# First layer's experts: every tile through all four experts, or rows sorted into slots by expert

## The edit

The preparation stores the normalised rows as they are, fills 67 slots of 128 rows (`xs0`) with zeros and stores the experts' norms turned. In the layer's stage two products and a chain of small DVE operations count, for each token and each chosen expert, the row of `xs0` that it gets; each expert's rows begin at a new slot. POOL scatters each tile's rows twice by indirect DMA. Each of 67 slots (2 x 32 + 4 - 1) goes through one expert, whose weights (1 MB) are fetched by the number in `expert`, and its output is stored to `ys0`. After the last slot, two rows per token are gathered and mixed. The SP queue, which followed DVE's order, gets an order of its own from the plan. In the first layer the experts may now run ahead of attention, up to its share divided by 0.86.

```diff
+        self.S0 = 2 * self.TILES + self.E0 - 1
@@ preparation
+            sp.wait_ge(zero_set, 1)
+            fill_slots(sp, d["xs0"], keep["zeros"], filled)
-                sp.dma_start(d["xnT0"].rearrange("k p t -> p k t")[:, :, bass.ds(it * TOK, TOK)],
-                             xnT[:].rearrange("p k t j -> p k (t j)")).then_inc(rows_stored, 16)
+                sp.dma_start(d["xn0"].rearrange("(n p) c -> p n c", p=P)[:, bass.ds(it * GT, GT), :], xn[:])\
+                    .then_inc(xn_stored, 16)
+            for e in range(S.E0):
+                sp.dma_start(d["lnT"][e], keep["ln"][:, e].rearrange("p n k -> p (n k)")).then_inc(ln_turned, 16)
+            sp.wait_ge(ln_turned, 16 * S.E0)
+                dve.wait_ge(xn_stored, 1 + 16 * it)
+    if pick is not None:
+        c.link(nc.vector.tensor_scalar(pick[:], big[1][:], 1.5, None, ALU.is_lt))
@@ the plan
+LATEST = {0: 0.86, 1: 1.0}
+def route_lanes(S, put, slots):
+    done = lambda name, n: [(name, n)] if n >= 0 else []
+    put("pe", "route", ("route", ()), 0.7, [], ("counted",))
+    put("dve", "route", ("route", ()), 9.0, [("counted",)], ("routed",))
+    for n in range(S.TILES):
+        put("sp", "row", ("row", (n,)), 0.6, done("scattered", n - ROWS_RING), ("row", n), lands=2.5)
+        put("pool", "scatter", ("scatter", (n,)), 2.6, [("routed",), ("row", n)], ("scattered", n), lands=2.5)
+    for n in range(slots):
+        put("sp", "fetch", ("fetch", (n,)), 3.0, [("routed",)] + done("out", n - WEIGHT_RING), ("fetch", n), lands=5.0)
+        put("sp", "slot", ("slot", (n,)), 0.6, [("scattered", S.TILES - 1)] + done("turn_x", n - SLOT_RING), ("slot", n), lands=2.5)
-    for n in range(S.TILES * S.E0):
+    for n in range(S.S0):
+        put("pe", "turn_x", ("turn_x", (n,)), 0.35, [("slot", n)] + done("hidden", n - 2), ("turn_x", n), frees=("x taken", n))
+        put("act", "x", ("turn_x", (n,)), 0.4, [("turn_x", n)] + done("hidden", n - 2), ("x taken", n))
-        put("dve", "out", ("out", (n,)), 0.48, [("out", n)] + (done("normed", t - GT) if e == 0 else []), ("added", n))
+        put("act", "out", ("out", (n,)), 0.4, [("out", n)] + done("slot stored", n - 2), ("slot taken", n))
+        put("sp", "store_slot", ("store_slot", (n,)), 0.5, [("slot taken", n)], ("slot stored", n), lands=2.5)
+def combine_lanes0(S, put):
+    for t in range(S.TILES):
+        put("pool", "gather", ("gather", (t,)), 2.6, [("slot stored", S.S0 - 1)] + done("mixed", t - 2), ("gathered", t), lands=2.5)
+        put("dve", "mix", ("mix", (t,)), 0.9, [("gathered", t)] + done("normed", t - GT), ("mixed", t))
+        put("dve", "out_stats", ("out_stats", (t,)), 0.85, [("mixed", t)] + done("normed", t - 1), ("varied", t))
+        put("pool", "out_rstd", ("out_rstd", (t,)), 0.6, [("varied", t)], ("out_rstd", t))
+        put("dve", "out_norm", ("out_norm", (t,)), 0.41, [("out_rstd", t)] + done("stored_ff", t - 1), ("normed", t))
+        put("pool", "gain", ("gain", (t,)), 1.5, [("normed", t)], ("gained", t))
+        put("sp", "store_ff", ("store_ff", (t,)), 0.5, [("gained", t)], ("stored_ff", t), lands=2.0)
-                limit = AHEAD + min(share(name) for name in ("scores", "peaks") if share(name) < 0.9999 or name == "scores")
+                limit = min(share(name) for name in ("scores", "peaks") if share(name) < 0.9999 or name == "scores")
+                limit = AHEAD + limit / LATEST[self.layer]
@@ the layer's stage, SP
-            for kind, args in plan.dve:
+            for kind, args in plan.sp:
...
+                    e = sp.value_load(route.expert[0:1, n:n + 1], min_val=0, max_val=S.E0 - 1)
+                    sp.dma_start(w1[ring][:], a["L0_ffn_w1"][bass.ds(e, 1)].rearrange("o (k p) f -> p (o k) f", p=P))\
+                        .then_inc(weights_in[ring], 16)
...
@@ POOL
+                    for j in range(2):
+                        at = bass.IndirectOffsetOnAxis(ap=route.slot[:, n, j:j + 1], axis=0)
+                        nc.gpsimd.indirect_dma_start(d["xs0"], at, row_x[ring][:], None).then_inc(scattered[ring], 16)
...
+                    for j in range(2):
+                        at = bass.IndirectOffsetOnAxis(ap=route.slot[:, t, j:j + 1], axis=0)
+                        nc.gpsimd.indirect_dma_start(pair_y[t % 2][:, j, :], None, d["ys0"], at).then_inc(gathered[t % 2], 16)
@@ DVE
+                    links.link(nc.vector.tensor_scalar(acc[:, t % GT], pair_y[t % 2][:, 0, :], route.coef[:, t, 0:1], None, ALU.mult))
+                    nc.vector.scalar_tensor_tensor(acc[:, t % GT], pair_y[t % 2][:, 1, :], route.coef[:, t, 1:2], acc[:, t % GT],
+                                                   ALU.mult, ALU.add).then_inc(mixed, 1)
@@ PE
+                    for k in range(KC):
+                        last = nc.tensor.transpose(bank(("x taken", n))[:, k * P:(k + 1) * P],
+                                                   slot_x[n % SLOT_RING][:, k * P:(k + 1) * P], keep["ident"][:])
-                    last = nc.tensor.matmul(bank(("norm", n))[:], XT[c % 2][:, k, (t % GT) * P:(t % GT + 1) * P], w1[:, k, e, :],
+                    last = nc.tensor.matmul(bank(("norm", n))[:], XT[n % 2][:, k], w1[n % WEIGHT_RING][:, k, :],
                                             start=k == 0, stop=k == KC - 1)
```

More of the change, by code:

```diff
@@ L18 @@
 SLOT = 32
+U32 = mybir.dt.uint32
+I32 = mybir.dt.int32
+FAR = 16384.0
 def scratch(nc, name, shape, dt):
@@ L78, in __init__, with clear_stale @@
         self.E1, _, self.F1 = a["L1_ffn_experts_gate"].shape
+        self.S0 = 2 * self.TILES + self.E0 - 1
+def clear_stale(engine, numbers):
+    numbers = sorted(numbers)
+    while numbers:
+        count = next((n for n in range(1, len(numbers)) if numbers[n] != numbers[n - 1] + 1), len(numbers))
+        engine.sem_clear(range(numbers[0], numbers[count - 1] + 1))
+        numbers = numbers[count:]
 def apart(engine, tick):
@@ L166, in _ @@
         def _(sp):
-            for stored in (rows_stored, q_stored, turned_stored):
+            for stored in (rows_stored, q_stored, turned_stored, xn_stored):
                 sp.sem_inc(stored, 1)
@@ L225, in _ @@
             pool_e.dma_start(scl[:], a["L0_attn_scale"].partition_broadcast(P)).then_inc(weights, 16)
+            nc.gpsimd.memset(keep["zeros"][:], 0.0).then_inc(zero_set, 1)
             nc.gpsimd.memset(ones[:], 1.0).then_inc(ones_set, 1)
@@ L505, in top_two, with fill_slots @@
         c.link(nc.vector.tensor_tensor(gate[:], out[:], bt(row[1][:]), ALU.mult))
+FILLS = 4
+def fill_slots(sp, slots, zeros, filled):
+    rows = slots.rearrange("(n p) c -> p n c", p=P)
+    count = rows.shape[1]
+    for n in range(FILLS):
+        part = slice(count * n // FILLS, count * (n + 1) // FILLS)
+        sp.dma_start(rows[:, part, :], zeros[:].unsqueeze(1).broadcast_to([P, part.stop - part.start, zeros.shape[1]]))\
+            .then_inc(filled, 16)
 PRODUCTS = ((0, 0), (0, 1), (0, 2), (1, 0), (1, 1), (2, 0))
@@ L727, in load_experts0 @@
 def load_experts0(sp, a, keep):
[L729 to L732, removed]
+    ln, ong, w_in = (keep[name] for name in ("ln", "ong", "w_in0"))
     sp.dma_start(ong[:, 0], a["L0_ffn_on_g"].partition_broadcast(P)).then_inc(w_in, 16)
@@ L750, in load_experts1, with __init__, set_up, count @@
     sp.dma_start(wd[:, E:, :], a["L1_ffn_shared_down"].rearrange("(e p) c -> p e c", p=P)).then_inc(w_in, 16)
+class Route:
+    def __init__(self, S, pool, E, slots, gate, pick):
+        self.S, self.E, self.slots, self.gate, self.pick = S, E, slots, gate, pick
+        NT = S.TILES
+        wide = [P, NT, E]
+        self.tri, self.ones = pool.sb("r_tri", [P, P]), pool.sb("r_ones", [P, P])
+        self.number, self.tile = pool.sb("r_number", [P, slots], I32), pool.sb("r_tile", [P, slots])
+        self.sums = [pool.sb(f"r_sums{n}", wide) for n in range(2)]
+        self.at, self.picked = pool.sb("r_at", wide), pool.sb("r_picked", wide)
+        self.over, self.before = pool.sb("r_over", [P, E, NT]), pool.sb("r_before", [P, slots, E - 1])
+        self.tiles, self.first = pool.sb("r_tiles", [P, E]), pool.sb("r_first", [P, E])
+        self.place_f, self.expert_f = pool.sb("r_place", [P, NT, 2]), pool.sb("r_expert_f", [P, slots])
+        self.slot, self.expert = pool.sb("slot_of", [P, NT, 2], U32), pool.sb("expert_of", [P, slots], I32)
+        self.coef = pool.sb("r_coef", [P, NT, 2])
+        self.tables = pool.sem("tables")
+    def set_up(self, nc, pool_e):
+        nc.gpsimd.memset(self.ones[:], 1.0).then_inc(self.tables, 1)
+        nc.gpsimd.memset(self.tri[:], 1.0).then_inc(self.tables, 1)
+        nc.gpsimd.iota(self.number[:], [[1, self.slots]], base=0, channel_multiplier=0).then_inc(self.tables, 1)
+        pool_e.wait_ge(self.tables, 3)
+        nc.gpsimd.affine_select(out=self.tri[:], in_=self.tri[:], compare_op=ALU.is_gt, fill=0.0, base=0,
+                                pattern=[[1, P]], channel_multiplier=-1).then_inc(self.tables, 1)
+    def count(self, nc, pe, bank, counted):
```

(142 more changed lines are left out.)

210 lines of the change are left out of this document (112 added, 98 removed).

## The program it belongs to

```python
g = softmax(einsum('bsd,ed->bse', layer_norm(h, rn_g, rn_b), router_w))
top2_w, top2_idx = top_k(g, 2)
top2_w = top2_w / (sum(top2_w) + EPS_GATE)
hid = einsum('bsd,edh->bseh', h, w1)                 # D 256, E 4, H 512
hid = relu(layer_norm(hid, ln_g, ln_b))
expert_out = einsum('bseh,ehd->bsed', hid, w2)
top2_out = take_along_axis(expert_out, idx, axis=-2)
out = sum(top2_out * top2_w[..., None], axis=-2)
return layer_norm(out, on_g, on_b)
```

## Baseline

| | |
|---|---|
| the three runs | 3255.38, 3258.0, 3259.32 us |
| the profiled execution: its time | 3250.47 us |
| its span | 3248.7 us |
| PE, DVE, ACT, POOL busy over the span | 2943.9, 2534.4, 1620.0, 498.9 us |
| mean granted clock of PE | 0.964 |
| moved by DMA | 193.89 MB, mean 60 GB/s |

### Its profile

How to read it: one execution, slowest core, us unless ns; L and a number is a source line. 1 busy time by engine, 2 the same in 40 slices (tenths; PEclk the granted TensorE clock), 3 DMA queues, 4 the chain that set the end, 5 groups by cost and what they waited for, 6 DMA issues and landing times. The chain is left out here.

```text
span 3248.7 us, 50191 instructions
## 1 busy us (share of the span) xinstructions
PE 2943.9 (91%) x17405; PEld 1507.9 (46%) x17652; DVE 2534.4 (78%) x6214; ACT 1620.0 (50%) x3428; POOL 498.9 (15%) x714
## 2 busy tenths in 40 slices
PE   5578999999999999999683899999999999999799
PEld 3333454454444454444352344444444444444388
DVE  6879888787978796863387888788878887878366
ACT  2332666565566565667332245555555555555411
POOL 3310111111111111111212000000000000000154
PEclk8787999999999999999897999999999999999999
DMA  6540010101010101000586504040404040400164
GB/s 231 191 127 9 10 43 9 44 9 45 9 43 11 43 11 41 8 7 8 186 278 162 69 2 57 9 62 4 62 4 64 13 54 15 51 9 6 46 195 140
DMA packets 255682, 193.89 MB, mean 60 GB/s; under 512 B 131025, under 2 KB 229362, under 8 KB 254418
## 3 DMA queue, kind: packets, MB, share of 16 engines
q1 hardware_dynamic: 254562, 188.81, 24.1%
q0 software_dynamic: 880, 1.98, 0.2%
HBM read 111.04 MB, written 79.69 MB: 59 GB/s over the span
## 5 line engine op out<-in xcount | busy, mean ns | idle before, releaser
L996 ACT ACTIVATE layer_probs<-layer_score 128x512 f32<-128x512 f32 (+3 forms) x2560 | 1263.5, 534 | 1112.0 <-PE layer_score L1170 874.6
L1036 DVE TENSOR_REDUCE layer_peaks<-layer_max 128x1 f32<-128x512 f32 x1536 | 976.7, 682 | 80.2 <-PE layer_max L1202 45.4
L1202 PE MATMUL layer_max<-layer_KZ,layer_QT 128*128 128x512 bf16 (+3 forms) x2417 | 771.3, 353 | 118.9 <-DMA layer_KZ<-kp 48.0
L1170 PE MATMUL layer_score<-layer_QT,layer_KZ 128*128 128x512 bf16 (+3 forms) x2456 | 761.4, 348 | 41.1 <-ACT layer_probs L996 23.0
L1039 DVE CUSTOM_DVE_ANT_0 layer_max<-layer_max,layer_reach 128x128 f32<-128x128 f32 (+3 forms) x1024 | 482.8, 511 | 100.1 <-PE layer_max L1202 93.7
L1183 PE MATMUL layer_sums<-layer_probs,layer_V 128*32 128x512 f32 (+3 forms) x5120 | 548.9, 536 | 2.2 <-POOL layer_probs L968 1.4
L1202 PEld LDWEIGHTS layer_max<-layer_KZ,layer_QT 128*128 128x128 bf16 x2560 | 236.1, 98 | 570.7 <-issue 203.7
L1170 PEld LDWEIGHTS layer_score<-layer_QT,layer_KZ 128*128 128x128 bf16 x2560 | 243.7, 98 | 404.2 <-ACT layer_probs L996 206.5
L968 POOL TENSOR_SCALAR_AFFINE_SELECT layer_probs<-layer_probs 128x512 f32<-128x512 f32 x256 | 163.1, 637 | 1566.8 <-ACT layer_probs L996 1566.6
L1253 PE MATMUL layer_work<-w,layer_hT 128*128 128x256 f32 x1024 | 300.7, 386 | 4.0 <-ACT layer_probs L996 0.9
L1234 PE MATMUL layer_work<-w,layer_XT 128*128 128x512 f32 x512 | 264.7, 601 | 2.5 <-DMA layer_XT<-xnT 2.3
(11 more groups left out here) (232 smaller groups left out, 2710.0 us busy)
## 6 DMA issues: line engine op xcount, KB each, us to landing
layer_QT<-qp SPq DMA_DIRECT2D x48, 256.0 KB, 13.9
layer_KZ<-kp SPq DMA_DIRECT2D x48, 256.0 KB, 15.4
va<-prep_va SPq DMA_DIRECT2D x8, 1024.0 KB, 3.9
layer_XT<-xnT SPq DMA_DIRECT2D x16, 512.0 KB, 4.3
layer_V<-va SPq DMA_DIRECT2D x8, 1024.0 KB, 8.7
y<-layer_y SPq DMA_DIRECT2D x64, 128.0 KB, 1.9
qp<-mid_part SPq DMA_DIRECT2D x8, 768.0 KB, 3.7
kp<-mid_part SPq DMA_DIRECT2D x8, 768.0 KB, 5.6
```

The source lines that it names most:

```text
L996: nc.scalar.activation(probs[:, m // 4 % QUADS, j, q0:TOK], score_b[m % SCORE_BANKS][:, q0:TOK], ACT.Exp)\
L1036: nc.vector.tensor_reduce(peaks[:, 4 * t + j, ch:ch + 1], max_b[k % MAX_BANKS][:], AX_X, ALU.max)\
L1170: nc.tensor.matmul(dst[:, q0:TOK], keys, queries, start=True, stop=True).then_inc(score_full, 1)
L1202: nc.tensor.matmul(dst[:, 0:w], queries, keys, start=True, stop=True).then_inc(peak_full, 1)
```

## Timing with the edit

Faster: a run takes 3.6% less time than it did.

| | time, median | ratio to the kernel before, same chip | profiled execution: time, span |
|---|---|---|---|
| before | 3256.69 us | 1 | 3250.47, 3248.7 us |
| after | 3138.47 us (3136.31 to 3141.19) | 0.9639, 95% interval 0.9622 to 0.9656 | span 3135.1 us |

The change is worth 118 us, 3.6%. The forecast was 3048 us and its range 2975 to 3130 us.

A forecast was written before the change was run, and what follows sets the result against it. The prediction took PE to bound the first layer's stage: 3258 - 285 (PE's net fall) + 25 (start) + 35 (end) + 15 (preparation) = 3048 us, range 2975 to 3130 us.

The forecast's parts named there:

- PE bounds the stage: First layer's stage, about 160 to 1560 us: PE ends last, 1321.59 of 1400 us busy, against DVE 1096.57 and ACT 802.90.
- A step is worth 5.0 us of PE, 305 us in all: First layer's stage: one tile through one expert costs PE 5.0 us; 128 such tiles become 67, so PE loses 305 us.
- 67 transposes of x, twice each, 20 us: First layer's stage: PE gets back 67 pairs of transposes of x, at 0.147 us each, 20 us.
- DVE comes nearer, to 965 us, so the old idle of 78 us stays: First layer's stage: DVE ends near 965 us busy, nearer to PE, so the remaining idle of 78 us stays.
- 25 us lost at the start and 35 at the end: First layer's stage: experts wait for 64 scatters, 25 us; 64 gathers follow the last tile beside attention alone, 35 us.
- 15 us in the preparation: Preparation stage: 8.8 MB of zeros written, 4.2 MB of weights no longer read, norm tables make a round trip: 15 us.
- The rival, 5 us of POOL for each indirect transfer: First layer's stage: each indirect transfer holds POOL 5 us, delaying gathers and experts; about 3310 us, chance of slower 0.04.

## Review

### Why the prediction was right in direction and too large in size

**The main cause.** The kernel is 118 us (3.6%) faster because the first layer's stage, where PE is busy 95% of the time, has 61 fewer steps of a tile through an expert. Halving the steps of the kernel before, with no routing at all, made it 256 us faster, 4.00 us a step; three quarters of them made it 131 us faster, 4.1 us a step. At 4.00 us, 61 steps are worth 244 us. The kernel after is 126 us short of that. The share that routing, slots and the combine gave back can also be seen from the other side: with 64 steps and no routing the kernel took 2996.89 us, a ratio of 0.9208, and the kernel after has 0.9639, which is 140 us of 3253. Its parts in the two traces are 17 us of later start, 35 us more PE work (3 more steps and the transposes of x; 1128.67 against 1093.41) and 92 us more idle PE time (130 against 39), 144 us together.

**PE bounds the stage: right.** With three quarters and with half the steps the time went on falling at the same rate, though DVE was busy 951 of 1132 us in the stage with half of them.

**A step is worth 5.0 us of PE, 305 us in all: wrong, and this is the step that failed.** The prediction priced a tile's pass through an expert by adding the busy times of three groups of instructions. Busy time in a group is a union within that group only. Instructions of different groups overlap on PE: in 330 to 1400 us of the kernel before, the PE product groups add up to 1378 us (314.2 + 309.3 + 241.2 + 217.6 + 208.7 + 60.1 + 16.7 + 10.4), in a window of 1070 us in which PE is busy 1034.5 us. A group's sum there counts 1.33 times. Scaled by 1034.5/1378 a step is 3.75 us of busy time. The runs agree: between the kernel with three quarters of the steps and that with half, PE's busy time in the stage fell by 121.3 us, 3.79 us a step. The time fell by 4.00 us a step, since some idle time goes with it. So the term was 61 us too large. The Trainium skill says in "Perfetto Trace Analysis", section "Identifying the Most-Contended Engine", that the busy share of matmuls is not a good measure of how close a kernel is to roofline, as PE's instructions are pipelined. This trace shows the overlap: its groups add up to more than the window.

**67 transposes of x, twice each, 20 us: about right.** PE's work above that of the kernel with half the steps is 35 us, of which three steps are 11 (3.79 us each), which leaves 24 for these transposes, the products of the routing and what the lower clock at the start costs: the mean granted clock is 0.79 in the stage's first 110 us and 0.95 in those of the kernel with half the steps. The three were not separated.

**DVE comes nearer, to 965 us, so the old idle of 78 us stays: right in DVE's busy time (991 us measured), wrong in what followed from it.** With DVE busy 951 of 1132 us, in the kernel with half the steps and no routing, PE's idle time in the stage was only 39 us. The old holes did not stay once the steps were gone.

**25 us lost at the start and 35 at the end: the start about right, the end too small, and the two terms were worked out from no row.** Against the kernel with half the steps and no routing, the kernel after has 92 us more idle PE time: 20 us in the stage's first 110 us, 64 us in its last 199 us and 7 us between. That the idle time as a whole, 130 us, lies near the forecast's 78 + 60 = 138 us is luck: the old idle time was taken to stay, and the end was priced too low. At the start PE waited 19.8 us for a causal mask that stood behind scatters on POOL, which themselves waited for rows that SP had queued behind 4 MB of the second layer's weights. With scatter and gather as plain copies in SP's queue the kernel still took 3129.85 us, some 8 us less with overlapping intervals, as PE then stood 22.0 us for the first slots' rows. At the end there are two losses: 37 us of holes while attention runs alone (161 us with PE busy 124.5), and 38 us in which PE does next to nothing as the combine finishes. The prediction counted only on holes in attention and did not work out the chain of a tile in the combine (gather, mix, norm, gain): two gathers stood on POOL before the reciprocal root that the next norm needs. With the reciprocal root put ahead of the gathers a tile's turn fell from 5.5 to 4.65 us and the kernel by 21 us. In that run the two instructions of a mix also took 0.35 and 0.48 us in place of 0.84 and 0.90, so the shorter turn is not all waiting for the root. With the experts let further ahead of attention (its share divided by 0.80 in place of 0.86) the kernel fell by 23 us. The two changes were not run together.

**15 us in the preparation: right.** The layer's stage starts 17 us later, and 17.4 us is DVE's one wait for the store of the normalised rows, which SP could issue only after 8.8 MB of zeros: it was at these four transfers for 21.7 us. By the Trainium skill, "DMA: Bandwidth & Descriptors", section "Issuing engines are not separate DMA queues", transfers share the same 16 DMA engines whoever issues them, so another queue for the zeros would not by itself take their bytes out of the way; no run here tried one.

**The rival, 5 us of POOL for each indirect transfer: did not occur.** That price rested on no row. One took 0.98 us (62.9 us for 64) and 0.3 us between two. Nor did the 64 MB of weights fetched again cost much: without them the DMA share in 300 to 1000 us fell from 0.37 to 0.15, and the time by some 8 us (ratio 0.9613 against 0.9639, with intervals that overlap).

The sum by runs and trace: 3257 - 244 for the steps + 17 for the later start + 24 for the added work + 91 for idle time (92 less some 1 us that belongs to three more steps) is 3145 us, 7 us above the measured 3138. Of these, about 4 us lie behind the stage, where the kernel with half the steps takes 1690 us and the kernel after 1686. So of the 90 us by which the forecast was too low, the price of a step is 61 us and the end of the stage 29 us; the small terms make up the rest.

### What to carry to other kernels

Price what leaves a pipelined PE by the union of a window, not by adding up groups: compare the groups' sum with the window's busy time first, and scale. Take the idle time that a new chain brings from a run of the kernel without that chain, and not from the old kernel, whose holes may go with the work that goes. If a new chain comes behind all of the old work (here scatter, experts, gather, norm), follow one turn of it through each engine's order before deciding how much of the other work to keep back for it to hide behind; here moving one 0.6 us instruction ahead of two gathers was worth 21 us, beside a gain of 118 us. In-order queues carry the cost of a wait to work that has nothing to do with it: the scatter that waits for its rows stops the masks, and the zeros stop a store. Moving such work to another in-order queue moves the wait with it.

### What the runs showed of the hardware

- An indirect DMA of 128 rows of 1 KB holds POOL for 0.98 us, with 0.3 us before the next.
- In the stage's middle, 700 us at a DMA share of 0.37 (115 GB/s) and at 0.15 (42 GB/s) gave PE 686.87 and 688.81 us of busy time: the extra traffic did not slow it.
- The mix on DVE, from SBUF into SBUF, took 0.84 and 0.90 us in the kernel after while POOL made gains, and 0.35 and 0.48 us in the run with the root ahead of the gathers, where POOL was at a root or an indirect transfer. That the two engines got in each other's way is a guess from these durations; it was not tried.
- PE's granted clock was 0.50, its lower level of 1.2 GHz, in the 38 us after attention, in which PE was nearly idle, and 1.00 in the middle of the stage. After the wait of 19.8 us at the start it was 0.50 too (236 to 242 us), and eight value products there took 1.94 us, where eight take 1.06 us at 1.00.
